# A language-model tower on one core: the steady-state loop over pairs of sequences written out

### Which function is being tuned?

```python
def tower(x):                                     # x: (32, 512) token ids
    ids = hash_ids(x, 262144)                     # from each token and the one before it
    h = (emb_weight[ids] @ proj_weight.T) * scale # 512 x 256 for each sequence
    h = h + mlstm(layernorm(h))                   # 8 heads, q/k of 16, v of 32, scan over time
    h = h + ffn(layernorm(h))
    return h

def ffn(x):
    cont   = sigmoid(x @ enc_W + enc_b) @ s2c_W + s2c_b          # 512 -> 64
    logits = tanh(cont @ rW1 + rb1) @ rW2 + rb2
    gates  = top-2 of softmax(logits), renormalized              # over 8 experts
    hid    = relu(einsum('nm,emh->enh', cont, We1) + be1)        # 8 experts of 256
    out    = sum over e of gates[e] * (hid[e] @ We2[e] + be2[e])
    return layernorm(sigmoid(sigmoid(out @ c2s_W + c2s_b) @ dec_W + dec_b))
```

### What was edited?

The two steps inside the engine loop are no longer a loop: every engine's program holds all 37 steps one after the other, each with constants for its sequence number. The parts, their order in a step, the buffers, the semaphores and the arithmetic are the same.

```diff
         def run_all(name, eng, parts):
-            for b in range(-3, 3):
-                run_step(name, parts, b, b % 2, b // 2)
-            with eng.Fori(0, (NB - 6) // 2) as i:
-                run_step(name, parts, i * 2 + 3, 1, i + 1)
-                run_step(name, parts, i * 2 + 4, 0, i + 2)
-            for b in range(NB - 3, NB + 2):
+            for b in range(-3, NB + 2):
                 run_step(name, parts, b, b % 2, b // 2)
```

### What does the profiler show before the change?

One profiled execution on the slowest core, in us unless ns is written; L12 is line 12 of the kernel. 1 busy time (PEld: TensorE's weight loads), 2 busy tenths in 40 slices (PEclk: granted clock), 3 DMA queues, 4 the chain that ended last, 5 costly groups with the idle time before them and its releaser, 6 DMA issues.

```text
span 2259.4 us, 46887 instructions
## 1 busy us (share of the span) xinstructions
PE 2067.4 (92%) x14243; PEld 1394.8 (62%) x14243; DVE 1485.5 (66%) x4407; ACT 1136.3 (50%) x2945; POOL 1066.4 (47%) x1262
## 2 busy tenths in 40 slices
PE   3589999999999999999998999999999999999985
PEld 2356666666665667666566666657656666766553
DVE  3446767677676767767676776667667666777643
ACT  0454555555554555545555555545544555555521
POOL 2544554445544445555444554544555554454412
PEclk8679999999999999999999999999999999999998
DMA  3112222221122221122222122222112222211211
GB/s 97 34 34 72 81 78 79 72 66 55 56 81 77 71 81 57 48 72 81 77 71 69 38 71 81 78 69 81 63 33 81 82 76 72 79 60 39 71 47 56
DMA packets 66537, 151.78 MB, mean 67 GB/s; under 512 B 12136, under 2 KB 46704, under 8 KB 62064
## 3 DMA queue, kind: packets, MB, share of 16 engines
q1 hardware_dynamic: 62192, 140.23, 19.7%
q0 software_dynamic: 4096, 8.40, 1.4%
HBM read 122.38 MB, written 26.21 MB: 66 GB/s over the span
## 4 chain that ended last, share of the span: by engine, by line
PE 61%; issue 8%; DVE 8%; DMA 7%; POOL 5%; SPq 3%; ACT 2%; DVEq 1%; POOLq 0%; ACTq 0%
PE Y L1303 7%; PE Y L1287 6%; PE X L275 5%; PE X L276 5%; PE X L277 5%; PE X L1247 5%; PE Y L1275 4%; PE Y L1276 3%; DMA W<-gd 3%; DMA decT<-gdec 3%; PE X L1206 2%; PE X L1223 2%; SPq L376 2%; PE X L1196 2%; POOL z L540 2%
## 5 line engine op out<-in xcount | busy, mean ns | idle before, releaser
L1032 DVE SCALAR_TENSOR_TENSOR hid<-Y,be1n,gb 128x512 f32<-128x512 f32 x512 | 365.7, 746 | 206.9 <-PE Y L1276 136.8
L620 ACT ACTIVATE W<-W,acol 128x64 f32<-128x64 f32 x1024 | 257.6, 335 | 324.2 <-POOL W L500 324.2
L1287 PE MATMUL Y<-hid,we 128*64 128x512 f32 x1024 | 274.9, 637 | 32.3 <-DVE hid L1032 32.3
L1275 PE MATMUL Y<-conth,we 128*128 128x512 f32 x512 | 235.7, 460 | 44.8 <-issue 23.2
L1303 PE MATMUL Y<-decw,hid 128*128 128x256 f32 x1024 | 234.5, 382 | 0.8 <-ACT hid L682 0.8
L500 POOL TENSOR_TENSOR W<-W,future 128x512 f32<-128x512 f32 x128 | 172.7, 1350 | 113.2 <-DMA W<-gd 113.2
L1276 PE MATMUL Y<-contl,we 128*128 128x512 f32 x512 | 207.4, 405 | 0.0
L1303 PEld LDWEIGHTS Y<-decw,hid 128*128 128x128 f32 x1024 | 189.6, 190 | 26.3 <-ACT hid L682 1.8
L513 POOL TENSOR_TENSOR cbd<-cst,blockmask 128x264 f32<-128x264 f32 x224 | 184.1, 831 | 43.6 <-DVE cst L892 32.7
L488 POOL TENSOR_TENSOR wv<-exs,rs 128x32 f32<-128x32 f32 x32 | 10.4, 325 | 410.6 <-ACT dcol L614 410.6
L1275 PEld LDWEIGHTS Y<-conth,we 128*128 128x128 f32 x512 | 98.5, 192 | 152.8 <-issue 83.8
(11 more groups left out here) (248 smaller groups left out, 4755.2 us busy)
## 6 DMA issues: line engine op xcount, KB each, us to landing
gb<-gs SPq DMA_DIRECT2D x32, 2048.0 KB, 7.1
W<-gd SPq DMA_DIRECT2D x128, 256.0 KB, 3.9
out<-z SPq DMA_DIRECT2D x32, 512.0 KB, 2.9
gdec<-dec SPq DMA_DIRECT2D x128, 64.0 KB
decT<-gdec SPq DMA_DIRECT2D x32, 256.0 KB, 3.9
e<-in_emb,idxs POOLq DMA_INDIRECT x128, 2.6
W<-in_we SPq DMA_DIRECT2D x2, 512.0 KB
gb<-in_wall SPq DMA_DIRECT2D x1, 784.0 KB
```

Source lines behind the costliest of these rows:

```text
L620: ins = act.activation(W[:, c, h * L:(h + 1) * L], W[:, c, h * L:(h + 1) * L], ACT.Exp, bias=acol[:, c, h:h + 1], scale=-1.0)
L1032: dve.scalar_tensor_tensor(out=hid[:, ch % 4, :], in0=Y[ch % 2][:], scalar=be1n[:, ch:ch + 1], in1=gb[:, ch // 2, :], op0=ALU.max, op1=ALU ...
L1275: mm(Y[ch % 2][:], w, conth[:], start=True, stop=False)
L1287: mm(Y[2][x:x + M, :], we2[:, ch, :], hid[:, ch % 4, :], start=ch == 1, stop=j == NCH // 2 - 1).then_inc(w2_t.sem, 1)
```

### How long did it take before?

| | before |
|---|---|
| median of 3 runs | 2268.53 us (2255.91 to 2273.24) |
| profiled execution, own time | 2261.22 us |
| span of the profile | 2259.4 us |
| instructions | 46887 |
| TensorE matmul (PE) busy | 2067.4 us, 92% |
| TensorE weight load (PEld) busy | 1394.8 us, 62% |
| VectorE (DVE) busy | 1485.5 us, 66% |
| ScalarE (ACT) busy | 1136.3 us, 50% |
| GpSimd (POOL) busy | 1066.4 us, 47% |
| mean granted TensorE clock | 0.955 |
| chain of waits that ended last | PE 61%, issue 8%, DVE 8%, DMA 7%, POOL 5%, sync queue 3% |

### Did it help?

The kernel now needs 2.8% less time.

| | before | after |
|---|---|---|
| median | 2269.46 us (4 runs, 2255.91 to 2273.24) | 2201.85 us (4 runs, 2200.14 to 2210.52) |
| ratio | 1 | 0.9717, 95% interval 0.9674 to 0.9761 |
| profiled execution, own time | 2261.22 us | 2200.14 us |
| span of the profile | 2259.4 us | 2198.3 us |
| TensorE busy | 2067.4 us | 2027.9 us |

The kernel is 2.8% faster by the ratio on record, which is worked out from the runs and is not the quotient of the two medians (that is 0.970).

A forecast was written before the change was run, and what follows sets the result against it. TensorE was taken to bound the kernel; removing the jumps was worth 13 x 4.0 = 52 us by waits or 13 x 3.8 = 49 us by windows, so 50 us off 2268.5 gave 2218 us, range 2190 to 2262.

The forecast's parts named there:

- the cost lies at the jumps: At the ends of loop passes: removing twelve jumps and the loop's entry and exit saves TensorE about 50 us.
- TensorE loses its own 2 us, and then 2 us more for VectorE: At each jump back: TensorE waits 2.0 us for issue, then 2.0 us for hid; 13 x 4.0 = 52 us.
- the two rows for two ends of a pass: Waits in 1000 to 1300 us: TensorE waits twice 2.0 us for issue and twice 2.0 us for hid.
- the row over the whole program: Ahead of the first expert matmul (L1275): TensorE idles 44.8 us over the program.
- The term that was mis-sized: TensorE's idle time from the jumps: 52 us by waits, 49 us by windows, taken as 50 us off 2268.5.
- a stall might only hide another wait: At the jumps: less than 50 us comes off if part of a stall hides a wait for gating or weights.
- The comparison of windows: TensorE idle 5.9 us a pass in the loop, 2.1 us in written-out code ahead; 13 x 3.8 = 49 us.
- The step of 66 us: Length of one step, from 178 us to near 2259 us over 32 sequences; two make a 132 us pass.
- The way to the other side: Late fetch of longer code stalls engines: 2 us a step ends at 2270 us, 4 us at 2320; slower 0.06.
- code is fetched again at a jump: In the loop: the instruction queue already moves 2.24 MB, so bodies are fetched again each pass; argued against late fetch.

### Why was the prediction right?

**The outcome and its cause.** The kernel became 2.8% faster (2269.46 to 2201.85 us, ratio 0.9717, interval 0.9674 to 0.9761). The prediction was 2218 us. The main cause is that VectorE no longer jumps back to the start of a loop body. At 12 places, the ends of the passes, it did nothing for 5.5 us on average (65.5 us in all), just where TensorE soon needs its output (hid, the relu and gating of an expert chunk). Three runs show it. With the loop left on VectorE alone and written out everywhere else the kernel took 2276.45 us, the time of before. With the loop on all engines but VectorE it took 2222.75 us, so that writing out VectorE alone buys 46.7 of the 67.6 us. And with no loop anywhere, but VectorE held for 5.47 us by a useless reduction ahead of every second step, 13 times, it took 2273.58 us.

**The step "the cost lies at the jumps".** The prediction priced the idle time at the ends of the passes. Right. With four steps in a pass, so that the registers stay and the passes fall from 13 to 6, the kernel took 2231.95 us. The count of passes alone gives 2201.9 + 6 x 5.2 = 2233 us, and a cost in every step, from the register arithmetic, would give 2264 us.

**The step "TensorE loses its own 2 us, and then 2 us more for VectorE".** The waits were there, but a little less than the sum made of them: the two rows for two ends of a pass gave 3.8 us a pass, not 4.0 (2.0 us is the longest), and there are 12 jumps, not 13, so 46 us and not 52; the row over the whole program had 44.8. The split was wrong. TensorE's own 2 us are almost free: with the loop on TensorE alone the kernel took 2211.21 us, 9.4 us over the kernel without a loop, or 0.7 us a pass. TensorE, back 2 us late, waits 28.7 us in all for hid ahead of the second expert matmul, where it waits 43.4 us with no loop. VectorE's return sets the time, and TensorE's jump lies in its shadow. The engines' shares do not add: VectorE alone makes 74.6 us, all the others together 20.9, all five 67.6.

**The term that was mis-sized.** The prediction took 50 us off, all as idle time of TensorE. In the two profiles the idle time fell by 21.6 us. Ahead of the first expert matmul of a step 41.1 us went (44.8 to 3.7), and 11 us of waiting for hid came up a few matmuls later in the step. That a stall might only hide another wait was named in the prediction as the way to a smaller gain, and was not priced. The comparison of windows that gave 3.8 us a pass took a stretch ahead of the loop as the measure, with 2.1 us idle in 132 us, the length of a pass; with no loop the steps in the middle of the kernel are idle 8.4 and 10.1 us of 300, about 4.1 us in 132. The loop's own idle time by its two windows is 5.8 us a pass, so the same estimate gives 1.7 us x 13 = 22 us, close to the 21.6. (The step of 66 us is not what the prediction's own figures give, (2259 - 178) / 32 = 65, but the trace bears it out: the 12 returns of VectorE lie 133.0 us apart on average.)

**The term that was missing.** TensorE's busy time fell by 39.5 us, and nothing in the forecast stood for it. Around a jump TensorE was busy 4.21 us of 8; right behind, the granted clock fell to 0.53 over 3 us and 0.75 over the next 8, so to its lower level, 1.2 GHz, for some 6.8 us. Eight matmuls of the second expert product took 3.68 us there and 1.94 us at the same place with no loop. The size fits: by the mean clocks of the two profiles, 0.955 and 0.971, TensorE spent some 203 and 128 us at the lower level, and half of the difference, an estimate of 38 us, is work that the upper level would have saved. The run with the useless reduction has the same fall (0.50 and 0.77) with no jump, so it follows the stall and not the loop; the run with the reduction of 2.81 us, where TensorE stalls 1.35 us, keeps 1.00 behind all 13. The Trainium skill, TensorE: Matmul & The Clock Gate, section "What's actually happening", gives the array's clock these two levels and says that the level follows how busy the engine has been; the windows here agree. The granted clock was in the profile before: 0.97 in the loop, and the fall behind the jump stands in its windows.

**What was luck.** The forecast of 50 us against 67.6 comes as near as it does because two errors offset each other: 28 us too much of idle time, and 39.5 us of busy time left out.

**The way to the other side.** It was that long code would be fetched late, at 2 us a step. It did not come: no new wait for issue of any size appears in the kernel after, and the two instruction queues move less, 1.87 and 0.83 MB against 2.24 and 0.92. That code is fetched again at a jump, as the prediction held, the packets show: the 12 jumps of VectorE alone go with 50 more packets of 8 KB, those of TensorE alone with 23 more of 16 KB. The Trainium skill, Runtime: NRT & Kernel Launch, section "Instruction fetch mechanics", says that prefetch of code is sequential, and that a taken branch to a target outside the pages held waits for a transfer. The waits of 2.0 us on TensorE and 5.3 us on VectorE at the jump and these packets agree in kind; in the wait of VectorE from 1101.60 to 1106.93 us two packets of the second queue move, in the half microseconds from 1101.5 and from 1104.5 us (the queue is not VectorE's alone). That the fetch fills the whole of these times no run here separates from the rest of what an engine does at a jump.

**What stays open.** ScalarE, GpSimd and the transfer queue bring some 11.5 us on top of TensorE's loop (2222.75 to 2211.21 us); which of the three was not tried. How the cost of VectorE's lateness rises between 2.81 and 5.47 us was not tried either. The split between idle time and clock is read from single profiles: 21.6 and 39.5 of 61.1 us.

### What carries over to other kernels?

Price a loop by what happens at its end on each engine: look for the idle time ahead of the first instruction of the body with nothing to release it, and compare it with the work that the bottleneck engine can do before it needs the late engine. In this kernel only lateness beyond that was paid for, and then a second time where the stall brought the granted clock down, so read the clock in windows of some microseconds behind each stall. Where code must stay short, more steps in a pass buy a part of the gain (here 6 passes instead of 13 bought 37.5 of 67.6 us), and writing out the one engine that comes back last can buy most of it (here 2.1 of 2.8%).

### What was unexpected of the hardware?

Delay on a helper engine had a knee. Holding VectorE 2.81 us at 13 places cost 0.7 us in all, holding it 5.47 us cost 71.7 us, that is 5.5 us for each, as much as the delay itself, although VectorE is idle for a third of the time. Between the profiles TensorE's idle time rose by 29.4 us and its busy time, for the same matmuls, by 39.7 us; its mean clock fell from 0.971 to 0.951. And a stall need not be long for that: with the loop on TensorE alone no wait in the loop was longer than 2.6 us, and the clock still fell behind 5 of its 12 jumps. The jump of VectorE took far longer than TensorE's, on average 5.5 us against 1.9 us without work, at the longest 6.6 against 2.6 us, though TensorE's part of the program is the longer one (14243 matmuls and as many weight loads, against 4407 instructions).
